# Two pairs' scatters interleaved one by one with the sends, and the last pair's routing moved ten blocks up

### Which function is being tuned?

```python
def layer(h, p):                                  # eight times
    q, k = phi(h @ wq + bq), phi(h @ wk + bk)     # phi = elu + 1, 16 heads of 8
    v = h @ wv + bv
    kv = einsum('bshd,bshm->bhdm', k, v)
    z = 1.0 / (einsum('bshd,bhd->bsh', q, k.sum(axis=1)) + 1e-06)
    h = ln(h + (einsum('bshd,bhdm,bsh->bshm', q, kv, z)) @ wo + bo)
    return ln(h + gelu(h @ w1 + c1) @ w2 + c2)

def expert_layer(x):                              # 8 experts, 2 for each token
    xn = layernorm(x) * gamma + beta
    probs = softmax((xn @ router_w.T) / 1.5)
    w, idx = top_k(probs, 2)
    y = silu(xn @ W1[e]) @ W2[e]                  # for the two experts e of a token
    return sum_over_the_two(w * y) + x

x = x + ln(layers(layernorm(x)))
x = expert_layer(x)
```

### Which lines change?

The sixteen scatters of pair 2 were issued in a row before send 8, and those of pair 3 in a row before send 33. Now one scatter follows each of the sends 7 to 22 (pair 2) and 24 to 39 (pair 3). The routing of pair 3 and the steps that lead to it stand about ten blocks earlier in the loops of all engines, the two last norms (`norm2`) of the last layer stand at blocks 2 and 3 instead of 11 and 12, and `sum_inv(2)` now follows both `inv_std2` of the last two halves. The computation is the same.

```diff
--- before.py
+++ after.py
@@ -779,17 +779,26 @@
                 g.tensor_tensor(g_shift[p][:, :], g_std[p][:, :], g_neg[p][:, :], ALU.mult)
                 g.tensor_scalar(g_one[p][:, :], g_std[p][:, :], 1.0, 1.0, ALU.mult, ALU.add).then_inc(fin_ready, 1)
 
+            def scatter_tile(u, k, t):
+
+                if t == 0:
+                    if u == 0 and k == 0:
+                        pool.wait_ge(filled, 16 * FILLS)
+                    pool.wait_ge(slot_done, u // 2 + 1)
+                    pool.wait_ge(xrow_done, u + 1)
+                at = (u % 2) * T + t
+                g.indirect_dma_start(
+                    out=xs, out_offset=bass.IndirectOffsetOnAxis(ap=slot_i[u // 2][:, k, at:at + 1], axis=0),
+                    in_=xrow[u % XROW][:, k, t, :], in_offset=None).then_inc(sent[u % XROW], 16)
+
             def scatter(u, k):
 
-                if u == 0 and k == 0:
-                    pool.wait_ge(filled, 16 * FILLS)
-                pool.wait_ge(slot_done, u // 2 + 1)
-                pool.wait_ge(xrow_done, u + 1)
                 for t in range(T):
-                    at = (u % 2) * T + t
-                    g.indirect_dma_start(
-                        out=xs, out_offset=bass.IndirectOffsetOnAxis(ap=slot_i[u // 2][:, k, at:at + 1], axis=0),
-                        in_=xrow[u % XROW][:, k, t, :], in_offset=None).then_inc(sent[u % XROW], 16)
+                    scatter_tile(u, k, t)
+
+            def scatter_part(p, i):
+
+                scatter_tile(2 * p + i // (2 * T), i // T % 2, i % T)
 
             def send_block(b):
 
@@ -819,25 +828,21 @@
             scatter(3, 0)
             scatter(3, 1)
             inv_std2(LAST, 3, 0)
+            inv_std2(LAST, 3, 1)
             sum_inv(2)
-            inv_std2(LAST, 3, 1)
             for b in range(N_BLOCKS):
-                if b == 8:
-                    for u in (4, 5):
-                        scatter(u, 0)
-                        scatter(u, 1)
-                elif b == 14:
+                if b == 5:
                     stack_inv(6)
                     stack_inv(7)
-                elif b == 22:
+                elif b == 13:
                     sum_inv(3)
-                elif b == 33:
-                    for u in (6, 7):
-                        scatter(u, 0)
-                        scatter(u, 1)
                 elif b in (50, 53, 56, 59):
                     keep_inv((b - 50) // 3)
                 send_block(b)
+                if 7 <= b < 7 + 4 * T:
+                    scatter_part(2, b - 7)
+                elif 24 <= b < 24 + 4 * T:
+                    scatter_part(3, b - 24)
 
 
         @block.scalar
@@ -1045,8 +1050,8 @@
             block_features(1)
             for b in range(N_BLOCKS):
                 silu(b)
-                if b in (11, 12):
-                    norm2(LAST, 3, b - 11)
+                if b in (2, 3):
+                    norm2(LAST, 3, b - 2)
                 if b + 2 < N_BLOCKS:
                     block_features(b + 2)
                 if b == 5:
@@ -1058,14 +1063,14 @@
                     exponentials(2)
                 elif b == 10:
                     token_rows(5)
-                elif b == 29:
+                elif b == 19:
                     feature_rows(6)
                     feature_rows(7)
-                elif b == 31:
+                elif b == 20:
                     token_rows(6)
-                elif b == 32:
+                elif b == 21:
                     token_rows(7)
-                elif b == 34:
+                elif b == 23:
                     exponentials(3)
                 elif b in range(61, 61 + 2 * HALVES, 2):
                     keep_sum((b - 61) // 2)
@@ -1524,6 +1529,8 @@
                 elif b in (3, 4):
                     sum_moments(b + 1)
                 elif b == 7:
+                    stack_moments(6)
+                    stack_moments(7)
                     logits(2)
                 elif b == 8:
                     routing(2)
@@ -1532,22 +1539,20 @@
                     weights(2)
                 elif b == 11:
                     table(2)
+                elif b in (5, 6):
+                    last_residual(b + 1)
                 elif b in (13, 14):
-                    last_residual(b - 7)
+                    outer_residual(b - 7)
                 elif b in (15, 16):
-                    stack_moments(b - 9)
-                elif b in (22, 23):
-                    outer_residual(b - 16)
-                elif b in (24, 25):
-                    sum_moments(b - 18)
-                elif b == 31:
+                    sum_moments(b - 9)
+                elif b == 20:
                     logits(3)
-                elif b == 32:
+                elif b == 21:
                     routing(3)
-                elif b == 34:
+                elif b == 23:
                     slots(3)
                     weights(3)
-                elif b == 35:
+                elif b == 24:
                     table(3)
                 elif b >= N_BLOCKS - 3:
                     add_results(b - N_BLOCKS + 3)
@@ -1860,7 +1865,7 @@
             flip_block(1)
             block_up(0)
             for b in range(N_BLOCKS):
-                if b in (4, 28):
+                if b in (4, 18):
                     u = 4 if b == 4 else 6
                     flips(u)
                     flips(u + 1)
@@ -1868,10 +1873,10 @@
                     flip_block(b + 2)
                 if b + 1 < N_BLOCKS:
                     block_up(b + 1)
-                if b in (10, 34):
-                    rank((10, 34).index(b) + 2)
+                if b in (10, 23):
+                    rank((10, 23).index(b) + 2)
                 block_down(b)
-                if b in (5, 29):
+                if b in (5, 19):
                     router_product(2 if b == 5 else 3)
```

### Where does the old version spend its time?

The page is one execution under the profiler, slowest core; times in us unless marked ns, Lnnn a source line. Parts: engine busy times, 40 slices in busy tenths (PEclk is TensorE's granted clock), DMA queues, the critical chain, the costliest instruction groups (busy, mean ns, idle before and its releaser), DMA issues.

```text
span 1150.1 us, 26779 instructions
## 1 busy us (share of the span) xinstructions
PE 1024.9 (89%) x7766; PEld 960.4 (84%) x7766; DVE 795.8 (69%) x2770; ACT 841.4 (73%) x1621; POOL 796.7 (69%) x1207
## 2 busy tenths in 40 slices
PE   5799999999988999999799999999999838988983
PEld 4698898999878989989798989899998738887982
DVE  6877777788756878877577777777789965453214
ACT  6777787788867878888588887878886736554572
POOL 5958777667665766676467666766767777776772
PEclk9999999999998999999999999999999859989997
DMA  3100100080035002600520053007000345655674
GB/s 130 47 1 15 39 28 2 16 160 11 12 61 106 11 1 61 115 10 15 95 69 11 15 90 81 2 15 135 20 2 4 88 140 172 196 148 147 204 243 152
DMA packets 85180, 82.50 MB, mean 72 GB/s; under 512 B 6779, under 2 KB 65791, under 8 KB 85024
## 3 DMA queue, kind: packets, MB, share of 16 engines
q1 hardware_dynamic: 80480, 72.18, 25.5%
q0 software_dynamic: 4544, 8.47, 2.1%
HBM read 45.15 MB, written 29.44 MB: 65 GB/s over the span
## 4 chain that ended last, share of the span: by engine, by line
PE 39%; DVE 24%; issue 15%; POOL 12%; ACT 5%; DMA 3%; SPq 2%; DVEq 0%; POOLq 0%; ACTq 0%
PE ps L1676 10%; PE ps L1610 6%; DVE stat L1082 5%; PE ps L1616 4%; PE ps L1642 4%; PE ps L1566 3%; PE ps L1564 3%; PE ps L1565 3%; DVE kt L1115 3%; POOL xs L790 3%; ACT s L899 3%; POOL ys L797 2%; PE ps L1842 2%; DVE x_lo L1163 2%; DVE kv L1126 2%
## 5 line engine op out<-in xcount | busy, mean ns | idle before, releaser
L899 ACT ACTIVATE s<-s,shift,rstd 128x128 f32<-128x128 f32 x512 | 210.4, 482 | 63.4 <-POOL shift L607 63.0
L1676 PE MATMUL ps<-this_w,hid 128*128 128x128 f32 x2048 | 249.1, 278 | 3.2 <-issue 3.2
L1676 PEld LDWEIGHTS ps<-this_w,hid 128*128 128x128 f32 x2048 | 240.7, 195 | 3.9 <-issue 3.8
L882 ACT ACTIVATE hid<-ps,col 128x512 f32<-128x512 f32 x256 | 157.0, 684 | 9.1 <-PE ps L1566 8.8
L605 POOL TENSOR_TENSOR rstd<-var,neg_half 128x4 f32<-128x4 f32 x136 | 144.0, 1059 | 20.9 <-POOL var L603 17.6
L644 POOL TENSOR_TENSOR res_a<-s,row 128x512 f32<-128x512 f32 x60 | 76.8, 1280 | 78.5 <-ACT s L899 78.5
L1564 PE MATMUL ps<-x_hi,this_w 128*128 128x512 f32 x256 | 110.7, 432 | 3.1 <-DVE x_lo L1163 3.0
L602 POOL TENSOR_SCALAR shift<-mv 128x4 f32<-128x4 f32 x136 | 28.3, 208 | 118.6 <-DVE mv L1086 117.5
L1082 DVE BATCH_NORM_STATS2 stat<-s 128x6 f32<-128x128 f32 x512 | 110.1, 276 | 0.3 <-issue 0.3
L1566 PE MATMUL ps<-x_hi,this_w 128*128 128x512 f32 x256 | 102.3, 400 | 0.0
L1565 PE MATMUL ps<-x_lo,this_w 128*128 128x512 f32 x256 | 102.2, 399 | 0.0
(11 more groups left out here) (217 smaller groups left out, 2769.0 us busy)
## 6 DMA issues: line engine op xcount, KB each, us to landing
xs<-pad SPq DMA_DIRECT2D x6, 2925.0 KB, 18.7
res_a<-w SPq DMA_DIRECT2D x39, 256.0 KB
xblk<-xs SPq DMA_DIRECT2D x78, 65.0 KB
raw_w<-w SPq DMA_DIRECT2D x18, 256.0 KB, 8.2
row<-rows SPq DMA_DIRECT2D x9, 512.0 KB, 5.0
this_w<-next_w SPq DMA_DIRECT2D x8, 512.0 KB, 3.5
this_qkv<-next_qkv SPq DMA_DIRECT2D x7, 384.0 KB, 2.6
scaled_w<-w SPq DMA_DIRECT2D x10, 256.0 KB
```

Of the source, the lines that this page charges most:

```text
L882: a.activation(hid[h][:, c, :], ps(3 + h + c), ACT.Gelu, bias=col[:, bass.ds(lw * FF + (C_C1 + c), 1)]).then_inc(hid_done, 1)
L899: ins = a.activation(dst[:, t, :], src[:, t, :], ACT.Identity, bias=shift[i][:, t:t + 1], scale=rstd[i][:, t:t + 1])
L1676: ins = t_.matmul(ps(3 if h == 0 else 6)[:, t * P:(t + 1) * P], hid[h][:, c, t * P:(t + 1) * P], this_w2[:, c, :], start=c == 0, stop=c == ...
```

### How fast was the old version?

| | us |
|---|---|
| median of 3 runs | 1147.3 |
| lowest, highest | 1145.89, 1147.42 |
| the profiled execution, its own time | 1151.9 |
| the profiled execution, its span | 1150.1 |
| PE busy | 1024.9 (89%) |
| ACT busy | 841.4 (73%) |
| POOL busy | 796.7 (69%) |
| DVE busy | 795.8 (69%) |
| POOL `xs` scatters, L790, 64 of them | 63.0 busy |
| chain that ended last | PE 39%, DVE 24%, issue 15%, POOL 12% |

### What was predicted before the run?

The prediction took TensorE's block 48, waiting for pair 3's last scatter, to bound the kernel: +13.3, +9.0 and -7.0 sum to +15.3 us; less a little for a shorter early stall, 1160 us, range 1151 to 1167.

### Faster or slower?

The kernel now needs 1.3% more time.

The changed kernel takes 1163.2 us (median of 7 runs, 1160.01 to 1166.87) against 1147.36 us before (median of 8): 15.8 us more, a ratio of 1.0133 with a 95% interval of 1.0116 to 1.015. The profiled execution of the changed kernel has a span of 1158.0 us.

The account below looks back on a forecast made before the run.

Parts of the forecast that it names:

- early stall that might be shorter: ScalarE, and behind it TensorE, standing about 9.4 us for the norm of half 6; a little was taken off the sum.
- The late start: Start of the loop: norm of half 6 waits for GpSimd's input, so pair 2's first scatter comes 13.3 us later.
- the moments now put ahead of the routing: Ahead of pair 2's routing: these moments add 1 to 2 us before pair 2's first scatter.
- Seven more sends before the last scatter: Between pair 2's first scatter and pair 3's last: 32 sends instead of 25, about 1.28 us each, +9.0 us.
- a wait and small work that went: On GpSimd: the 3.98 us wait for pair 3's slots goes, 3 us of small work moves ahead of the scatters: -7.0.
- The last scatter and block 48: Pair 3's last scatter comes 15.3 us later, near 1073, and TensorE's block 48 near 1078.
- the wait of 4.93 us in the middle of the loop: TensorE's wait at 1008.90: it vanishes, but only lengthens the wait at block 48.
- Behind block 48: From block 48 on, TensorE and the loads set the pace as before; GpSimd's smaller backlog there gives nothing.
- a slow clock only behind the early stall: Start of the loop: a slower clock after the stall, counted within block 4 coming some 12 us later.

### Why was the prediction right, and where its terms were off?

**The outcome.** It was forecast that the time would rise from 1147.3 to 1160 us, with a range of 1151 to 1167, because TensorE's block 48 waits for the last scatter of pair 3 and that scatter would come later. It rose to 1163.2 us. The terms of the forecast add up to 15.3 us, that is 1162.6; 2.6 us were taken off for an early stall that might be shorter. The cause holds: pair 3's last scatter came 14.3 us later, counted from block 0, and block 48 with it; with pair 3's scatters in a row before send 24 instead of dealt out behind sends 24 to 39, TensorE's wait at block 48 fell from 16.89 us to none and the kernel was 13.5 us faster (1.0015 of the time before instead of 1.0133), with the same instructions on every engine.

**The late start, forecast at 13.3 us up to pair 2's first scatter.** The last layer's two last norms were put behind the SiLU of block 2, but their input is ready on GpSimd only after eight scatters that did not move. ScalarE waited 9.59 us there (9.4 were forecast). The delay went round: ScalarE holds block 4, VectorE's moments of half 5 stand behind block 4, and GpSimd waited 9.17 us for them before its first send. Counted from block 0, GpSimd had these moments 10.7 us later (32.4 for 21.6), where some 12 were forecast, and the first scatter came 12.1 us later (50.7 for 38.6), 1.2 us less than forecast. Between the two it lost another 1.3 us, where the forecast had 1 to 2 for the moments now put ahead of the routing. With the two norms moved to blocks 6 and 7, where their input is ready, the first scatter came 9.8 us earlier again and the kernel took 1151.65 us, 1.0055 of the time before. So about 9 us of the loss are this one placement, and it is the larger part.

**Seven more sends before the last scatter, forecast at +9.0 us, less 7.0 us for a wait and small work that went.** Between pair 2's first scatter and pair 3's last the changed trace has 83.4 us (1067.45 - 984.08), the one before 81.1 (1057.80 - 976.68): +2.3 us, for a forecast of +2.0. Each term is found in the traces. There are 32 sends in this stretch instead of 25, and GpSimd has no wait above 0.6 us in it, so every send counts. The wait of 3.98 us for pair 3's slots is gone, and 2.6 us of small work (four instructions) now stand ahead of the stretch: 6.6 us for 7.0. But read as "this is what dealing out costs", the 9 us would be wrong. With the scatters in rows again, and the routing still early, the kernel took 1157.78 us, 1.0103 of the time before: only 3.4 us came back, where I had expected 9. There the early rows of pair 3 waited 10.77 us on ScalarE for a value that GpSimd works out behind the row of sixteen scatters, TensorE stood for 11.41 us, and GpSimd then ran out of results to send. The prediction had not asked what a row would cost under the new routing, since the change did not make that kernel.

**The last scatter and block 48.** Forecast: the last scatter 15.3 us later. In the trace, counted from block 0, it was 14.3 us later (12.1 and 2.3), and block 48 too (138.6 for 124.3). Forecast and found as well: the wait of 4.93 us in the middle of the loop, at 1008.90, vanished and gained nothing, as the wait at block 48 grew from 5.20 to 16.89 us.

**Behind block 48.** Forecast: no gain there. The trace has 86.0 us from block 48 to the end for 87.7 before, a gain of 1.7 us that wasn't counted. Most of it lies at the last blocks, where TensorE waited 4.3 us in three waits for the loads of its rows before and 2.4 us in two after; why these waits were shorter was not settled. Against it stands TensorE's clock after the wait, which was slow in both kernels, and longer so after the change. The first fence is the kernel before, the second the changed one:

```profile
1062.00:1067.00 5.00, 4.63 (x30) 4.63 (x31) 0.41 (x2) 1.66 (x4) 3.78 (x5) 0.68 0.42 120
```

```profile
core 0: us, PE busy (x) PEld busy (x) DVE busy (x) ACT busy (x) POOL busy (x), PEclk, DMA share, GB/s
1055.00:1072.00 17.00, 0.12 (x2) 0.00 (x0) 0.41 (x2) 0.00 (x0) 13.03 (x14) 0.56 0.15 41
1072.00:1077.00 5.00, 4.99 (x24) 4.99 (x25) 0.41 (x2) 1.51 (x3) 3.17 (x4) 0.50 0.58 180
1077.00:1100.00 23.00, 23.00 (x205) 23.00 (x205) 4.95 (x24) 12.53 (x24) 15.27 (x20) 0.99 0.72 212
```

The columns are the stretch, its length, busy time and count of PE, PEld, DVE, ACT and POOL, the granted clock, and the share and rate of the DMA engines. Over the 17 us in which TensorE stands, the granted clock is 0.56 on average; for the 5 us after the wait it is 0.50, 1.2 GHz, and then back at 0.99, near 2.4 GHz. This is about 2.5 us of lost speed (5 us at half clock, an estimate). Before the change the 5 us around the end of the wait had 0.68 on average, so some of this loss was there already: the first two blocks behind the wait took 6.5 us after the change and 5.5 before. The forecast counted a slow clock only behind the early stall, not here. The Trainium skill, "TensorE: Matmul & The Clock Gate", section "What's actually happening", states that the array's clock is at half after idling, until activity releases it. The trace agrees, with 0.50 behind the wait.

**What is left.** In the traces the stretch from block 0 to the end is 12.6 us longer (224.6 for 212.0), in the timed runs the kernel is 15.8 us slower. The trace of before is of an execution of 1151.9 us, 4.5 over its median, and that of after of one of 1159.8, 3.4 under its own. How the spread between executions divides between the loop and the layers ahead of it was not settled, so some 3 us of the measured loss have no place in the traces.

**When a scatter has landed.** The last scatter, from its start to the end of the wait for it, in the chain of work that ended last in the changed kernel; then, from SyncE's timeline, the load of block 48 that waited for it:

```profile
1067.45 2.37 DMA xs<-xrow,slot_i
```

```profile
1070.11 0.33 SPq L456 DMA_DIRECT2D xblk<-xs  x1
```

The last scatter started at 1067.45 and released the load's wait 2.37 us later, at 1069.82, although GpSimd shows it as busy for only 0.96 us; the load was issued at 1070.11. The Trainium skill, "Perfetto Trace Analysis", section "DMA Instruction — SWDGE (GPSIMD)", says that the profiler's end of such an instruction is the end of descriptor writing and not of the data movement. The trace agrees: what SyncE waited for came 1.4 us after the row's own end at 1068.41.

### What carries over to other kernels?

Before a stream of small transfers is dealt out among others, find who needs its last element: 16 scatters with one behind each send finish 16 sends later than 16 in a row ahead of the first of these sends. Here the last of them came 21 us later that way, and TensorE waited 17 us for it. Work moved earlier in one engine's program is only early if its input is; the moved norm waited 9.6 us for GpSimd, and through two more engines the wait came back to GpSimd itself, which then waited 9.2 us. Two moves can depend on each other, though each looks harmless alone: the early routing stalled 11 us with the scatters in rows and not at all with them dealt out.

### What did the runs show of the hardware?

An indirect DMA on GpSimd costs the same in a row as between sends to another buffer: a scatter and its gap took 1.26 us in a row (1057.80 to 1059.06 before the change) and 1.27 us when dealt out (1067.45 to 1068.72 after). A send followed by a send took 1.28 us (1128.74 to 1130.02 in the kernel with pair 3's scatters in a row). The rival that alternating two kinds of indirect DMA costs time of its own has no support in these traces.
